# Shared expert of the second half of the tokens placed behind the routed blocks, with a read-back of its output rows

**Profile.** One profiled execution on the slowest core, in us unless ns is written; L12 is line 12 of the kernel. 1 busy time (PEld: TensorE's weight loads), 2 busy tenths in 40 slices (PEclk: granted clock), 3 DMA queues, 4 the chain that ended last, 5 costly groups with the idle time before them and its releaser, 6 DMA issues.

```text
span 235.1 us, 4680 instructions
## 1 busy us (share of the span) xinstructions
PE 215.9 (92%) x1474; PEld 185.7 (79%) x1474; DVE 149.6 (64%) x332; ACT 117.7 (50%) x232; POOL 123.2 (52%) x112
## 2 busy tenths in 40 slices
PE   4989999999999999999795999999999999999930
PEld 3667767788999899998674888898888898888920
DVE  0599879999979889798977793473333343343310
ACT  3576768726955566588224524433345334443220
POOL 2435222364689999889625104655446564463222
PEclk9999999999999999999999999999999999999995
DMA  6764528122132444241015202233332243222322
GB/s 193 243 217 141 164 113 260 56 67 67 41 118 68 156 159 156 91 155 48 0 47 158 89 3 45 49 54 62 52 62 45 45 65 69 47 47 25 42 25 25
DMA packets 12918, 20.98 MB, mean 89 GB/s; under 512 B 2048, under 2 KB 7808, under 8 KB 12896
## 3 DMA queue, kind: packets, MB, share of 16 engines
q1 hardware_dynamic: 9248, 15.71, 20.6%
q0 software_dynamic: 3648, 4.98, 12.9%
HBM read 16.10 MB, written 4.59 MB: 88 GB/s over the span
## 4 chain that ended last, share of the span: by engine, by line
PE 49%; DMA 24%; DVE 10%; issue 7%; ACT 4%; POOL 2%; POOLq 1%; SPq 0%; ACTq 0%; DVEq 0%
DMA out_dram<-probs,tok 20%; PE bankR L364 5%; PE bankQ L244 4%; PE bankS L244 4%; PE bankP L244 4%; PE bankQ L246 4%; PE bankQ L245 4%; PE bankP L246 4%; PE bankP L245 4%; DMA raw<-kvq_dram 3%; PE bankS L246 3%; PE bankS L245 3%; ACT probs L814 3%; PE bankR L411 2%; PE bankP L341 2%
## 5 line engine op out<-in xcount | busy, mean ns | idle before, releaser
L1437 POOL DMA_INDIRECT out_dram<-probs,tok x19 | 30.1, 1582 | 51.4 <-ACT probs L814 44.1
L1419 POOL TENSOR_TENSOR reg<-raw,reg 128x768 fp32r<-128x768 f32 x16 | 30.9, 1938 | 3.6 <-ACT reg L763 3.2
L1428 POOL DMA_INDIRECT probs<-x2d,tok x19 | 20.3, 1068 | 13.6 <-issue 10.8
L244 PE MATMUL bankS<-reg,hT 128*128 x76 | 21.7, 285 | 1.8 <-DVE hT L1220 1.8
L814 ACT ACTIVATE probs<-bankS,wgt_tab 128x256 f32<-128x256 f32 x14 | 6.6, 474 | 32.6 <-DMA out_dram<-probs,tok 27.5
L1220 DVE TENSOR_TENSOR hT<-bankR,hT 128x512 fp32r<-128x512 f32 x19 | 13.1, 691 | 15.2 <-ACT hT L798 15.1
L1387 POOL TENSOR_TENSOR w_lo<-raw,w_hi 128x512 fp32r<-128x512 f32 x8 | 10.4, 1301 | 23.0 <-ACT w_hi L687 23.0
L245 PE MATMUL bankS<-reg,hT 128*128 x76 | 21.6, 285 | 0.0
L246 PE MATMUL bankS<-reg,hT 128*128 x76 | 21.5, 283 | 0.0
L1211 DVE TENSOR_TENSOR gT_lo<-bankS,gT_hi 128x256 fp32r<-128x256 f32 x19 | 8.0, 423 | 20.6 <-ACT gT_hi L784 20.6
L1400 POOL TENSOR_TENSOR probs<-probs,rcp 128x1024 f32<-128x1024 f32 x8 | 15.2, 1906 | 4.8 <-DVE rcp L1002 4.6
(11 more groups left out here) (265 smaller groups left out, 674.6 us busy)
## 6 DMA issues: line engine op xcount, KB each, us to landing
raw<-ffn_dram SPq DMA_DIRECT2D x18, 384.0 KB, 3.2
raw<-kvq_dram SPq DMA_DIRECT2D x6, 384.0 KB, 3.3
probs<-wo_dram SPq DMA_DIRECT2D x8, 256.0 KB, 3.1
x_sb<-x_dram SPq DMA_DIRECT2D x1, 1024.0 KB, 6.2
x2d<-xn SPq DMA_DIRECT2D x8, 128.0 KB, 1.7
out_dram<-x_sb SPq DMA_DIRECT2D x8, 128.0 KB
raw<-kvq_dram SPq DMA_DIRECT2D x2, 256.0 KB, 3.7
probs<-x2d,tok POOLq DMA_INDIRECT x19, 2.9
```

Source lines behind the costliest of these rows:

```text
L244: eng.matmul(acc, l_hi, r_hi, start=start, stop=False, **kw)
L1419: pool.tensor_tensor(lo, raw[:, (m + 2) % RS, :], hi.bitcast(F32), ALU.subtract).then_inc(wf_lo, 1)
L1428: pool.indirect_dma_start(out=x_blk[:, i % 4, :], out_offset=None, in_=x2d[:, :], in_offset=bass.IndirectOffsetOnAxis(ap=tok[:, i:i + 1], ...
L1437: pool.indirect_dma_start(out=out[:, :], out_offset=bass.IndirectOffsetOnAxis(ap=tok[:, i:i + 1], axis=0), in_=y_blk[:, i % 4, :], in_offs ...
```

**Starting point.**

| what | value |
|---|---|
| time, median of 3 runs (range) | 236.77 us (236.69 to 238.15) |
| span of the profiled execution | 235.1 us |
| busy: PE, DVE, ACT, POOL | 215.9, 149.6, 117.7, 123.2 us |
| 130 to 220 us, PE busy | 9 or more tenths in every slice of the page |
| PE busy from 225 to 230 us, from 230 to 235 us | 1.83 us, 0.00 us |

**Computes.**

```python
x = x + tanh(g_xattn) * cross_attention(layernorm(x), ctx, mask)     # x: 4 x 256 tokens of 256 numbers
xt = layernorm(x).reshape(1024, 256)
def swiglu(t, wu, wg, wd): return silu(t @ wu.T) * (t @ wg.T) @ wd.T
probs = softmax(xt @ gate_w.T)                  # 4 experts
weight, idx = top_k(probs, 2)
combine = zeros(1024, 4).at[rows, idx].add(weight)
y = sum(combine[:, e:e+1] * swiglu(xt, w1[e], w3[e], w2[e]) for e in range(4))   # hidden 512
y = y + swiglu(xt, sw1, sw3, sw2)               # shared expert, hidden 256
out = x + tanh(g_ffn) * y
```

**Patch.** The shared expert of the tokens 0 to 511 stays ahead of the blocks, and its four tiles go to the output as before. The rows of the tokens 512 to 1023 are stored without their shared expert, right after attention; the first scatter waits for these five stores. The up matmuls of the second half stand behind the last block's hidden transpose, its down matmuls at the end. After the last scatter, these 512 rows are read back from the output, the shared expert is added, and they are stored again. For the tokens 0 to 511 the choice of experts (`choose`, `places`), the token table and the reading of the tokens stand earlier on DVE and PE, and the first gathers ahead of the last weight split on POOL. The work of the second group's lists is spread over the blocks 0 to 6, about one block later than before.

```diff
 GROUPS = [(0, 4), (4, 8)]
+NF = 4
...
         up_ps = [bankP, bankQ]
-        su_ps = [(bankP[:, 0, :], bankP[:, 1, :]), (bankQ[:, 0, :], bankR[:, 0, :])]
+        su_ps = [(bankP[:, 0, :], bankP[:, 1, :]), (bankQ[:, 0, :], bankR[:, 0, :]),
+                 (bankQ[:, 0, :], bankQ[:, 1, :]), (bankP[:, 0, :], bankP[:, 1, :])]
         turn_ps = bankS[:, 0, :]
         y_acc = bankS[:, 1, 0:D]
-        sd_ps = [bankQ[:, 1, 0:D], y_acc]
+        sd_ps = [b[:, h, 0:D] for b, h in ((bankQ, 1), (bankS, 1), (bankQ, 0), (bankR, 0),
+                                           (bankR, 1), (bankS, 0), (bankR, 0), (bankS, 1))]
...
             store_x2(7)
-            for n in range(NT):
+            sp.wait_ge(x1_ok, NT)
+            sp.dma_start(out[NF * P:, :].rearrange("(t p) d -> p t d", p=P),
+                         x_sb[:, NF * D:].rearrange("p (t d) -> p t d", d=D)).then_inc(base_st, 16)
+            for n in range(NF):
                 sp.wait_ge(xf_ok, n + 1)
                 sp.dma_start(out[cols(n), :], xtile(n)).then_inc(base_st, 16)
-            sp.wait_ge(base_st, 16 * NT)
+            sp.wait_ge(base_st, 16 * (NF + 1))
             sp.wait_ge(y_add, 16 * NBLK)
+            sp.dma_start(x_sb[:, NF * D:].rearrange("p (t d) -> p t d", d=D),
+                         out[NF * P:, :].rearrange("(t p) d -> p t d", p=P)).then_inc(back_ld, 16)
+            for n in range(NF, NT):
+                sp.wait_ge(xf_ok, n + 1)
+                sp.dma_start(out[cols(n), :], xtile(n)).then_inc(last_st, 16)
+            sp.wait_ge(y_add, 16 * NBLK)
+            sp.wait_ge(last_st, 16 * (NT - NF))
...
                 pe.wait_ge(x2_lo, 4 * hf + 4)
-                wait(pe, s_gate, u - 1)
+                if u >= JS:
+                    pe.wait_ge(h_gate, NBLK - 1 if u == JS else NBLK)
                 for k in range(KD):
                     c = slice((mat * KD + k) * P, (mat * KD + k + 1) * P)
-                    mm = split3(pe, su_ps[j][mat], w_hi[:, j, c], w_lo[:, j, c], xT_hi[:, k, t], xT_lo[:, k, t], k == 0, k == KD - 1)
+                    mm = split3(pe, su_ps[u][mat], w_hi[:, j, c], w_lo[:, j, c], xT_hi[:, k, t], xT_lo[:, k, t], k == 0, k == KD - 1)
                 mm.then_inc(s_up, 1)
-            def shared_down(n):
-                hf = n // 4
-                pe.wait_ge(s_lo, JS * (hf + 1))
-                wait(pe, xf_ok, n - 1)
-                if n == 0:
+            def shared_down(n, j):
+                hf = n // NF
+                if n == 0 and j == 0:
+                    pe.wait_ge(s_lo, JS)
                     pe.wait_ge(settled, 1)
-                if n == 1:
+                if n == 1 and j == 0:
                     pe.wait_ge(lg_rd, NT - 1)
-                for j in range(JS):
-                    mm = split3(pe, sd_ps[n % 2], sT[hf][:, 0, j, cols(n % 4)], sT[hf][:, 1, j, cols(n % 4)],
-                                w_hi[:, j, UPC:FFC], w_lo[:, j, UPC:FFC], j == 0, j == JS - 1)
-                mm.then_inc(s_dn, 1)
+                if n == NF and j == 0:
+                    pe.wait_ge(s_lo, JS + 1)
+                if n == NF + 2 and j == 0:
+                    pe.wait_ge(h_lo, NBLK)
+                if n == NT - 1 and j == 0:
+                    pe.wait_ge(y_ok, NBLK)
+                if n in (NF, NF + 2) and j == 1:
+                    pe.wait_ge(s_lo, JS + 2 + (n - NF) // 2)
+                mm = split3(pe, sd_ps[n], sT[hf][:, 0, j, cols(n % NF)], sT[hf][:, 1, j, cols(n % NF)],
+                            w_hi[:, j, UPC:FFC], w_lo[:, j, UPC:FFC], j == 0, j == JS - 1)
+                if j == JS - 1:
+                    mm.then_inc(s_dn, 1)
...
                 if i == 0:
-                    pe.wait_ge(s_gate, 2 * JS)
+                    pe.wait_ge(s_gate, JS)
                 hi = e_hi[:, bass.ds(e, 1), :].rearrange("p a (j c) -> p (a j) c", c=FFC)
...
             gate_logits(4)
+            places(0)
             attend(7, 0)
...
             shared_up(0, 0)
-            places(0)
             shared_up(0, 1)
...
             shared_up(1, 0)
-            turn_x2(7)
+            token_table(0)
             shared_up(1, 1)
             gate_logits(6)
-            shared_up(2, 0)
-            shared_up(2, 1)
+            turn_x2(7)
+            shared_down(0, 0)
+            shared_down(0, 1)
             gate_logits(7)
-            shared_down(0)
-            shared_down(1)
-            token_table(0)
-            shared_up(3, 0)
-            shared_up(3, 1)
-            shared_down(2)
-            shared_down(3)
+            for n in range(1, NF):
+                shared_down(n, 0)
+                shared_down(n, 1)
             e = [expert_of(0)]
-            shared_down(4)
-            shared_down(5)
-            shared_down(6)
             turn_block(0)
-            shared_down(7)
             pe.wait_ge(wf_lo, NM)
...
                 if i == 1:
-                    pe.wait_ge(xf_ok, NT)
-                if i == 2:
+                    pe.wait_ge(xf_ok, NF)
+                if i == 3:
                     token_table(1)
...
                     down_block(i - 1, e[i - 1])
-                if i == 5:
+                if i == 6:
                     weight_table(1)
             turn_hidden(NBLK - 1)
+            shared_up(2, 0)
             down_block(NBLK - 1, e[NBLK - 1])
+            shared_up(2, 1)
+            shared_up(3, 0)
+            shared_up(3, 1)
+            pe.wait_ge(g_lo, NBLK)
+            for j in range(JS):
+                for n in range(NF, NT):
+                    shared_down(n, j)
...
                     act.wait_ge(pv_ps, NT)
-                wait(act, s_lo, u - 1)
-                act.activation(s_hid[:, u % 2, :], su_ps[u % JS][0], ACT.Silu).then_inc(s_silu, 1)
+                if u >= JS:
+                    act.wait_ge(h_ps, NBLK - 1 if u == JS else NBLK)
+                act.activation(s_hid[:, (u + u // JS) % 2, :], su_ps[u][0], ACT.Silu).then_inc(s_silu, 1)
...
                 act.wait_ge(s_gate, u + 1)
-                act.copy(sT[u // JS][:, 0, u % JS, :], s_hid[:, u % 2, :]).then_inc(s_hi, 1)
+                act.copy(sT[u // JS][:, 0, u % JS, :], s_hid[:, (u + u // JS) % 2, :]).then_inc(s_hi, 1)
+            def shared_split_half(hf):
+                act.wait_ge(s_gate, 4 + hf)
+                c = slice(hf * 2 * P, (hf + 1) * 2 * P)
+                act.copy(sT[1][:, 0, 1, c], s_hid[:, 0, c]).then_inc(s_hi, 1)
...
                 if i == 0:
-                    act.wait_ge(s_lo, 2 * JS)
+                    act.wait_ge(s_lo, JS)
                 wait(act, h_ps, i - 1)
...
                 if i == 0:
-                    act.wait_ge(s_dn, NT)
+                    act.wait_ge(s_dn, NF)
                 wait(act, y_ps, i - 1)
...
             act.activation(warm[:, :], mhalf[:, 0:1], ACT.Silu)
+            split_w(15)
             normal_x2(6)
             shared_silu(0)
-            split_w(15)
             split_w(16)
-            normal_x2(7)
             split_x2(6)
             shared_split(0)
+            normal_x2(7)
+            shared_silu(1)
+            c = [tokens_of(0)]
+            split_w(17)
+            c.append(tokens_of(1))
             split_x2(7)
-            shared_silu(1)
-            split_w(17)
             shared_split(1)
-            shared_silu(2)
-            c = [tokens_of(0)]
-            shared_split(2)
-            shared_silu(3)
-            c.append(tokens_of(1))
-            shared_split(3)
             for i in range(2, FIRST - 1):
                 c.append(tokens_of(i))
-            raise_e(1)
             split_block(0)
             c.append(tokens_of(FIRST - 1))
+            raise_e(1)
...
                     act.activation(warm[:, :], mhalf[:, 0:1], ACT.Silu)
-                if i > 1 and i + FIRST - 1 - (i == 2) < NBLK:
-                    c.append(tokens_of(i + FIRST - 1 - (i == 2)))
+                if i == 3:
+                    c.append(tokens_of(FIRST))
+                if i == 4:
+                    c.append(tokens_of(FIRST + 2))
+                if i > 4 and i + FIRST - 1 < NBLK:
+                    c.append(tokens_of(i + FIRST - 1))
                 silu_block(i)
...
                     out_block(i - 1, c[i - 1])
-                if i == 2:
-                    c.append(tokens_of(FIRST + 1))
+                if i in (3, 4):
+                    c.append(tokens_of(FIRST + 1 if i == 3 else FIRST + 3))
             split_hidden(NBLK - 1)
+            shared_silu(2)
             out_block(NBLK - 1, c[NBLK - 1])
+            shared_split(2)
+            shared_silu(3)
+            shared_split_half(0)
+            shared_split_half(1)
...
                 dve.wait_ge(s_up, 2 * u + 2)
-                dve.tensor_tensor(s_hid[:, u % 2, :], su_ps[u % JS][1], s_hid[:, u % 2, :], ALU.mult).then_inc(s_gate, 1)
+                o = (u + u // JS) % 2
+                dve.tensor_tensor(s_hid[:, o, :], su_ps[u][1], s_hid[:, o, :], ALU.mult).then_inc(s_gate, 1)
+            def shared_gate_half(hf):
```

(106 more changed lines are left out.)

**Predicted.** The chain of token table, token list and gather sets the first block's start; then TensorE and the successive scatters keep the pace. Last scatter 8.5 us sooner, end 7.6 us longer: 236.8 - 8.5 + 7.6 = 235.9 us; predicted 235.6, between 232.2 and 239.2.

**Effect.** Slower: a run takes 5.1% more time than it did.

The changed kernel takes 249.33 us (median of 4, 247.83 to 251.1) against 236.8 us: a ratio of 1.0513, 95% interval 1.0466 to 1.056. It is slower by 12.5 us. The profiled execution has a span of 247.5 us against 235.1 us, so 12.4 us of it can be read from the two traces.

What follows compares the result with a forecast made beforehand.

Steps and rivals of the forecast that it cites:

- a front (the time ahead of the first block) shorter by 10.5 us: Ahead of the blocks: with choice and spots sooner, the first block starts at about 119.3 instead of 129.80 us.
- 2 us given back in the blocks: In the blocks: TensorE waits for block 5's gather, about 4 us later in their pace; with the weights, 2 us lost.
- 7.6 us given back at the end: Behind the last scatter, in a row: read-back 3.7 us, four VectorE additions about 1.9 us, store 1.7 us and its wait.
- the moved matmuls finish under the last scatter: At the end: the second half's shared expert matmuls finish under the last scatters and cost nothing.
- The way to slower that was named: Block 5's gather and the weights hold TensorE 5 us and the read-back takes 5 us: 240 us; slower given 0.24.
- clearly faster: In the blocks: no stall, giving 233.5 us; faster by over 1% given 0.36.

**Why the prediction was wrong.**

The forecast was about level (235.6 us) from three terms: a front (the time ahead of the first block) shorter by 10.5 us, 2 us given back in the blocks, 7.6 us given back at the end. Measured, the front is 0.5 us longer, the blocks 5.2 us and the end 6.7 us (0.5 + 5.2 + 6.7 = 12.4 us of loss). So the step that failed is the first: with choice and spots sooner, the token table was to stand at 109.5 us and the first block to start at 119.3 us; they came at 115.90 and 130.28 us.

**Main cause.** The change pays its costs, 6.7 us behind the last scatter and 5.2 us in the blocks, but the front that should have paid for them gained nothing: the first block starts at 130.28 instead of 129.80 us. The shared expert was a filler there. What the first block waits for is the choice of experts, the token table, the lists and the gather, and this chain of small DVE operations ran into POOL's weight splits (subtractions of 128x768 elements, 1.8 us each, that form the low parts of the expert weights). With POOL's last six splits cut to 8 of 768 columns the first block starts at 120.08 us, close to the 119.3 us forecast, and the time falls from 249.33 to 240.89 us. The forecast gave the choice, the spots and the lists no more time in their new place than in the old one, where the choice took 1.6 us and no split ran beside it. There a wait held the next split back until the choice was done; the change took this wait out, and in the new place two earlier splits, which wait for nothing of it, run beside the choice.

**The mechanism, in two parts.** The first part is on DVE. The first choice took 4.6 instead of 1.6 us because two of its operations (`gt`, `rest`) ended only with the split that ran beside them; after it, the second spot operation and the list scan met further splits. Over the usual lengths that is 1.33 + 1.64 + 1.10 + 1.64 = 5.7 us for the four longest (1.54, 1.81, 2.31 and 1.84 against 0.21, 0.17, 1.21 and 0.20 us). The second part is on TensorE, which had lost the matmuls that used to fill such waits. It waited 3.2 us behind the choice and 1.7 us behind the lists; with the splits cut, 0.2 us is left of both. A third wait, 2.2 us for the low part of the shared expert's hidden rows, is not due to the splits: it is 2.49 us with them cut. Behind the first and behind the last two of these waits TensorE ran at the 1.2 GHz level: the 24 attention matmuls took 5.7 us (105.31 to 111.00) instead of 3.2 us before the change, and the 24 matmuls of the shared expert's down part, with four small router matmuls among them, 5.9 us (122.76 to 128.66) instead of 3.4 us with the splits cut, where the clock stayed at 1.00. Together 3.0 + 1.7 us of waits and 2.5 + 2.5 us of clock are 9.7 of the 10.2 us between the two first blocks.

Holding two splits until the choice was done, with the choice still early, removed the 3.2 us wait and the first of these slow stretches, and the time was 244.58 us. With the choice put back it was 244.83 us. So its place in DVE's queue is not at fault, and an early choice alone brings nothing either. The Trainium skill, page "SBUF — State Buffer", section "SBUF: two separate sides", says that DVE, in an operation with two SBUF inputs, and GpSimd share a pair of ports as an exclusive lock, which the one that starts first holds for its whole instruction. The trace agrees: three of these operations, each with two SBUF inputs and 0.2 us long by itself, started after the split beside them and ended within 0.08 us of its end.

**The blocks: right mechanism, wrong size.** The forecast had the gather of block 5 come 4 us later in the pace of the blocks and put 2 us on that and the weights. It came 7.0 us later (20.4 us after the first block instead of 13.4 us), TensorE waited 2.7 us for it, and the stretch from the first block to the last scatter grew by 5.2 us. With these lists one block sooner, the stretch was 100.1 instead of 104.9 us and the time 245.15 us, so the late lists are nearly the whole of this term. Of the 5.2 us, 3.9 us lie ahead of the sixth scatter (it starts 40.7 us after the first block instead of 36.8 us), the gather's 2.7 us among them. The other 1.3 us lie in the sixth scatter and those behind it, each of which waits for the one before: three of them took 5.3, 4.9 and 4.5 us to land, where before the change none took over 4.0 us. Why these three were slow stays open.

**The end: right.** Forecast 3.7 us of read-back, 1.9 us of additions, 1.7 us of store and a wait, 7.6 us; measured 6.7 us, with 3.73 us for the read-back. Leaving the read-back out shortened the end by 3.7 us. That the moved matmuls finish under the last scatter held barely: TensorE ends at 238.2 us, the last scatter lands at 239.0 us. That they cost nothing held with room, since the additions wait for the read-back until 242.8 us; without the read-back the chain that ends last runs through these matmuls.

**The way to slower that was named.** It was a 5 us hold in the blocks and a read-back of 5 us, 240 us. The first came true (5.2 us), the second did not (3.73 us); a front that gains nothing was not among the ways. The front itself varies: in the run without the read-back, which leaves the front as it was, the first block started at 128.80 us, so the 0.5 us longer is no more than level. With two of the faults mended (two splits held until the choice was done, the lists of the second group one block sooner) the kernel takes 241.07 us, 1.0162 times the one before: in its trace the first block is 4.2 us sooner than before the change, the blocks are level (99.9 against 99.7 us), and from the start of the last scatter to the end it takes 12.9 instead of 5.6 us. No run had the cut splits and the sooner lists together; their single gains, 8.44 and 4.18 us, give an estimate of 249.33 - 8.44 - 4.18 = 236.7 us, level with the kernel before. By this estimate the change would not have been clearly faster even without its two faults.

**What to carry to other kernels.**

Work that only fills an engine's waiting time is worth nothing when it is moved away, unless the chain that the engine waits for is short by itself; and an engine left idle may lose its clock as well, as TensorE did here (0.50 behind the 3.2 us wait). Before small DVE operations are moved, look at POOL's rows at the place where they will run: a long POOL operation there can hold one of them up to its own end (here a split of 1.8 us added up to 1.6 us to an operation of 0.2 us). Work that follows the moved stretch (here the lists of the second group) has to move with it, or the gain turns into a wait later (here 2.7 us).

**What the runs showed of the hardware.**

A DVE operation on 4 columns took 1.84 us beside a POOL subtraction of 1.83 us, and 0.20 us without it. Operations that read an operand from PSUM were not held in these rows: with the choice put back, `x_sb<-bankS,tga,x_sb` (0.47 us) and `place<-bankQ,rest` (0.17 us) ran in the midst of two POOL splits, from 104.31 to 107.97 us, while `nblk<-count_i` (4 columns, all in SBUF) took 1.38 instead of 0.16 us and ended at 112.81 us, with a split that ended at 112.78 us. TensorE's clock stayed at 1.00 behind a wait of 2.49 us with the splits cut; in the changed kernel it stood at 0.50 behind a wait of 3.21 us, and again behind waits of 1.74 and 2.16 us with 0.9 us between them.
